# Token scales stored as rows of 512 B after a transpose, not as columns of 4 B numbers

**Trace summary.** How to read it: one execution, slowest core, us unless ns; L and a number is a source line. 1 busy time by engine, 2 the same in 40 slices (tenths; PEclk the granted TensorE clock), 3 DMA queues, 4 the chain that set the end, 5 groups by cost and what they waited for, 6 DMA issues and landing times.

```text
span 3228.1 us, 47328 instructions; the slowest of 8 cores (3185.1 to 3228.1 us)
## 1 busy us (share of the span) xinstructions
PE 2888.3 (89%) x15204; PEld 1438.9 (45%) x15204; DVE 2221.4 (69%) x2814; ACT 1607.1 (50%) x2005; POOL 811.6 (25%) x1231
## 2 busy tenths in 40 slices
PE   5678877887788779978999999999999999999997
PEld 2444444444444445433444444444444444444443
DVE  0434556634346554499888888988888898888880
ACT  2344333344433323255566556656665665656563
POOL 0000000000001000013344434434443443344331
PEclk9889999998899889999999999999999999999999
DMA  7699799998979998334564665556466656646556
GB/s 133 91 146 141 110 124 161 138 141 112 145 119 143 111 146 92 61 72 118 149 168 154 167 170 151 169 155 173 147 169 167 161 162 161 176 142 166 154 146 171
DMA packets 250244, 458.44 MB, mean 142 GB/s; under 512 B 91008, under 2 KB 95360, under 8 KB 241808
## 3 DMA queue, kind: packets, MB, share of 16 engines
q1 hardware_dynamic: 235520, 415.56, 61.6%
q0 software_dynamic: 14480, 39.85, 7.2%
HBM read 352.52 MB, written 92.31 MB: 138 GB/s over the span
## 4 chain that ended last, share of the span: by engine, by line
PE 62%; DMA 18%; DVE 9%; issue 6%; ACT 3%; POOL 0%; SPq 0%; DVEq 0%; another core or an unknown queue 0%; ACTq 0%; POOLq 0%
PE ps L695 23%; PE ps L660 21%; DMA stage<-w1t 9%; DMA stage<-w2t 8%; PE ps L630 5%; PE ps L615 4%; PE ps L538 4%; PE ps L558 3%; DVE HI L922 2%; DMA WkS<-wk 1%; DVE H L887 1%; DVE H L881 1%; DVE hs L864 1%; PE ps L547 1%; ACT ob L1068 1%
## 5 line engine op out<-in xcount | busy, mean ns | idle before, releaser
L660 PE MATMUL ps<-XQ,w1r 128*128 128x512 bf16 x4096 | 931.7, 381 | 23.4 <-DVE hs L864 21.3
L695 PE MATMUL ps<-w2r,HQ 128*128 128x512 fp8e4 x4096 | 931.0, 380 | 15.0 <-ACT ob L1068 13.7
L1029 ACT ACTIVATE H<-H,convb,tapw 128x512 f32<-128x512 f32 x512 | 388.6, 806 | 590.6 <-DVE H L887 590.5
L660 PEld LDWEIGHTS ps<-XQ,w1r 128*128 128x128 fp8e4 x4096 | 400.9, 98 | 506.0 <-issue 34.6
L695 PEld LDWEIGHTS ps<-w2r,HQ 128*128 128x128 bf16 x4096 | 398.9, 98 | 506.0 <-issue 37.4
L864 DVE TENSOR_TENSOR hs<-ps,sxb 128x1024 f32<-128x1024 f32 x256 | 312.1, 1219 | 193.6 <-PE ps L660 191.7
L476 POOL COPY hs<-carry 128x4 f32<-128x4 f32 x256 | 207.6, 811 | 607.9 <-DVE H L887 558.2
L881 DVE SCALAR_TENSOR_TENSOR H<-hs,tapa 128x512 f32<-128x512 f32 x512 | 359.8, 743 | 0.0
L887 DVE SCALAR_TENSOR_TENSOR H<-hs,tapb,H 128x512 f32<-128x512 f32 x512 | 359.8, 743 | 0.0
L455 POOL TENSOR_SCALAR small<-small 128x1 f32<-128x1 f32 x64 | 17.4, 271 | 1251.3 <-DVE small L813 1189.5
L538 PE MATMUL ps<-Wv,XT 128*128 128x512 bf16 x1024 | 256.9, 401 | 78.3 <-ACT PT L973 64.9
(11 more groups left out here) (100 smaller groups left out, 2347.9 us busy)
## 6 DMA issues: line engine op xcount, KB each, us to landing
w2r<-w2q_s SPq DMA_DIRECT2D x256, 512.0 KB, 3.6
w1r<-w1q_s SPq DMA_DIRECT2D x256, 256.0 KB, 3.2
xres<-x SPq DMA_DIRECT2D x64, 512.0 KB, 19.7
x_s<-x2b SPq DMA_DIRECT2D x64, 512.0 KB
stage<-w1t SPq DMA_DIRECT2D x32, 1024.0 KB, 19.8
stage<-w2t SPq DMA_DIRECT2D x32, 1024.0 KB, 20.0
ob<-x_s POOLq DMA_DIRECT2D x64, 512.0 KB, 7.2
y<-ob SPq DMA_DIRECT2D x64, 512.0 KB, 5.7
```

Source lines behind the costliest of these rows:

```text
L660: mm = e.matmul(bank(2 * half + c), w1r[n % 6][:, cd * 256 + c * 128:cd * 256 + (c + 1) * 128], XQ[u % 2][:, cd * 512:(cd + 1) * 512], sta ...
L695: mm = e.matmul(bank(4 + 2 * q + h), HQ[:, k * 512 + tok:k * 512 + tok + 128], w2r[m % 4][:, c * D + h * 512:c * D + (h + 1) * 512], start ...
L1029: e.activation(hslot(2 * P + c), hslot(2 * P + c), AF.Silu, bias=convb[:, ch:ch + 1], scale=tapw[:, ch:ch + 1]).then_inc(S["aSilu"], 1)
```

**Timings so far.**

| | before |
|---|---|
| time, median of 3 runs | 3238.88 us (3234.51 to 3437.92) |
| the profiled execution | 3229.6 us, span 3228.1 us |
| spans of the cores | 3185.1 to 3228.1 us |
| PE, DVE, ACT busy | 89%, 69%, 50% of the span |
| DMA packets | 250244, of them 91008 under 512 B |
| PE busy, 100 to 1200 us | 870 of 1100 us |

**Computes.**

```python
def act_quant(x):                       # one scale for each token
    scale = 127.0 / clip(max(abs(x), axis=-1), 1e-05)
    return clip(round(x * scale), -128, 127) / scale
def weight_quant(w):                    # ternary weights
    scale = 1.0 / clip(mean(abs(w)), 1e-05)
    return clip(round(w * scale), -1, 1) / scale
bit_linear = lambda x, w: act_quant(x) @ weight_quant(w).T

w = softmax(where(causal, (x @ Wq) @ (x @ Wk).T / sqrt(1024), -inf))
x = layernorm(x + w @ (x @ Wv))         # x: 32 x 2048 x 1024, f32
h = bit_linear(x, w1)                   # w1: 4096 x 1024
h = silu(depthwise_conv1d(h, conv_w, conv_b))
x = layernorm(x + bit_linear(h, w2))
```

**Change tried.** After every fourth tile, four columns of `sxa` are transposed in one TensorE instruction into a PSUM bank of the ring (4 partitions x 128 numbers), ScalarE copies them to a small buffer `sxrow`, and SP stores them as four rows of 512 B, where it stored one column of 128 numbers of 4 B for each tile. Fifteen such units go through the ring, two tiles after their last tile at the earliest; the sixteenth is made at the start of the feed-forward stage in bank 4. `sxrow` lies where the slots of `H` come to lie later, so VectorE waits for the last stores before it writes there.

```diff
@@ -97,7 +97,8 @@
     b = t // 2 + 1
     means = [("S", s[1], 0) for s in weight_steps()[t - 1] if s[0] == "mean"] if t else []
     return (([] if t % NTS else values_of(t))
-            + ([("Q", b, 2 * (t % 2) + k) for k in range(2)] if 2 * b < NT else []) + means)
+            + ([("Q", b, 2 * (t % 2) + k) for k in range(2)] if 2 * b < NT else []) + means
+            + ([("C", t // 4 - 1, 0)] if t % 4 == 2 and t >= 6 else []))
 
 
 def build_program():
@@ -197,6 +198,7 @@
     QT = [at(f"QT{k}", ND * 256, BF16, oD + 32768 + 4096 * k) for k in range(2)]
     xb = [at(f"xb{k}", D, BF16, oD + 40960 + 2048 * k) for k in range(2)]
     colsum = at("colsum", 16, F32, oD + 45056)
+    sxrow = [at(f"sxrow{k}", 128, F32, oD + 45056 + 512 * (k + 1)) for k in range(2)]
     V = at("V", NTS * D, BF16, oD + 49152)
     xb0 = [at(f"xb0{k}", D, BF16, oD + 49152 + 28672 + 2048 * k) for k in range(2)]
     xres = [at(f"xres{k}", D, F32, oE + 4096 * k) for k in range(8)]
@@ -233,9 +235,9 @@
         return (xb0 if t < AHEAD else xb)[t % 2]
 
     stage_sems = (
-        "pRing pS pA pF1 pX pTm pBc pF2 "
+        "pRing pS pA pC pF1 pX pTm pBc pF2 "
         "vW vC vS vL vU vTern vMean vE vT vM vF vQ "
-        "aInit aRing aS aN aAbs aX aSilu aMag aSq aQ aYe aYs aY "
+        "aInit aRing aC aS aN aAbs aX aSilu aMag aSq aQ aYe aYs aY "
         "gInit gN gFill gSave gClr gM gY").split()
     S = {n: es.enter_context(nc.semaphore(n)) for n in stage_sems}
     NSLOT = {"c": 4, "wq": 1, "wk": 2, "wv": 2, "xr": 8, "x2o": 2, "xqo": 2,
@@ -298,8 +300,6 @@
                 w.wait_ge(S["vU"], 6 * t + 6)
                 e.dma_start(d_xq[t * 128:(t + 1) * 128, :], xq2[t % 2][:, :]
                             ).then_inc(slot("xqo", t)[0], 16)
-                e.dma_start(d_sx[t * 128:(t + 1) * 128].unsqueeze(1), sxa[:, t:t + 1]
-                            ).then_inc(slot("sxo", t)[0], 16)
 
             def load_stage(step):
                 kind, second, p = step
@@ -319,6 +319,14 @@
                 w.wait_ge(S["vTern"], 3 * m + 3)
                 e.dma_start((d_w2q if second else d_w1q)[p], w8[m % 2][:, :]
                             ).then_inc(slot("pst", m)[0], 16)
+
+            def store_scales(u):
+                if u < NU - 1:
+                    w.wait_ge(*evicted(("C", u, 0)))
+                else:
+                    w.wait_ge(S["aC"], 1)
+                e.dma_start(d_sx[512 * u:512 * (u + 1)].rearrange("(q p) -> q p", p=128),
+                            sxrow[u % 2][0:4, :]).then_inc(slot("sxo", u)[0], 16)
 
             def load_tokens(u):
                 if u >= 2:
@@ -336,8 +344,7 @@
             def load_scales(u):
                 if u >= 2:
                     w.wait_ge(S["vE"], NP * (u - 1))
-                t = min(4 * u + 4, NT - 1)
-                for k in (t - 1, t):
+                for k in (u, min(u + 1, NU - 1)):
                     w.wait_ge(*slot("sxo", k))
                 if u == NU - 1:
                     w.wait_ge(DS["zr"][1], 16)
@@ -369,6 +376,8 @@
             for t in range(NT):
                 if t >= 2:
                     store_x2(t - 2)
+                if t % 4 == 3 and t >= 7:
+                    store_scales(t // 4 - 1)
                 if t + 7 < NT:
                     load_xres(t + 7)
                 for step in WSTEPS[t]:
@@ -401,6 +410,8 @@
             for n in range(LAST):
                 if n == 1:
                     store_x2(NT - 1)
+                if n == 7:
+                    store_scales(NU - 1)
                 if 6 <= n + 5 < PAIRS:
                     load_w1(n + 5)
                 u, k = divmod(n, NP)
@@ -581,6 +592,10 @@
                                      Pb[:, c * 128:(c + 1) * 128], identB[:, :])
                 return mm
 
+            def c_unit(u, b):
+                w.wait_ge(S["vU"], 6 * (4 * u + 3) + 2)
+                return e.transpose(bank(b)[0:4, 0:128], sxa[:, 4 * u:4 * u + 4], identF[:, :])
+
             def ring(units):
                 for u in units:
                     r = RING_NO[u]
@@ -596,6 +611,8 @@
                         mm = x_unit(u[1], b)
                     elif u[0] == "S":
                         mm = s_unit(u[1], b)
+                    elif u[0] == "C":
+                        mm = c_unit(u[1], b)
                     else:
                         mm = p_unit(u[1], u[2], b)
                     mm.then_inc(S["pRing"], 1)
@@ -683,7 +700,7 @@
                 w.wait_ge(S["aQ"], 8 * u + c0 + 1)
                 w.wait_ge(*slot("w2", m))
                 if m == 0:
-                    w.wait_ge(S["vL"], 5 * NT)
+                    w.wait_ge(S["aC"], 1)
                     w.wait_ge(S["aX"], NP)
                 for c in range(4):
                     k = 4 * c0 + c
@@ -724,6 +741,9 @@
                     first_token(n)
                 if n == 0:
                     values(NT - 1)
+                if n == 6:
+                    w.wait_ge(S["vL"], 5 * (NT - 1) + 2)
+                    c_unit(NU - 1, 4).then_inc(S["pC"], 1)
                 for v in scales_of(n):
                     token_maxima(v, n)
                 if n >= LAG:
@@ -876,6 +896,9 @@
                 q = 2 * P
                 if q >= RING:
                     w.wait_ge(S["vQ"], (q - RING) // 4 + 1)
+                if P == 11:
+                    w.wait_ge(*slot("sxo", NU - 2))
+                    w.wait_ge(*slot("sxo", NU - 1))
                 for c in range(2):
                     ch = (q + c) % NH
                     e.scalar_tensor_tensor(
@@ -953,6 +976,9 @@
                     r = RING_NO[u]
                     w.wait_ge(S["pRing"], r + 1)
                     src = bank(6 + r % 2)
+                    if u[0] == "C":
+                        scales_row(u[1], 6 + r % 2).then_inc(S["aRing"], 1)
+                        continue
                     if u[0] == "V":
                         i = u[1] % NTS
                         dst = V[:, i * D + u[2] * 512:i * D + (u[2] + 1) * 512]
@@ -972,6 +998,11 @@
                         src = src.bitcast(BF16)[:, 0:n]
                     e.copy(dst, src).then_inc(S["aRing"], 1)
 
+            def scales_row(u, b):
+                if u >= 2:
+                    w.wait_ge(*slot("sxo", u - 2))
+                return e.copy(sxrow[u % 2][0:4, :], bank(b)[0:4, 0:128])
+
             def exponent(t):
                 n = 128 * (t % NTS + 1)
                 w.wait_ge(S["vS"], 3 * t + 3)
@@ -1095,6 +1126,9 @@
                     magnitudes(n - 2)
                 if 0 <= n - 1 < PAIRS:
                     silu(n - 1)
+                if n == 6:
+                    w.wait_ge(S["pC"], 1)
+                    scales_row(NU - 1, 4).then_inc(S["aC"], 1)
                 for u, g in quant_of(n):
                     convert(u, g)
                 for yt in pass_ended(n):
```

**Forecast.** The prediction took weight loads, delayed by scale stores in their queue, to bound the attention stage. It summed 3239 - 125 + 15 to about 3130 us, between 3035 and 3225, with 0.63 on faster by over 2%.

**Outcome.** The edit saved 5.2% of the run time.

The changed kernel took 3070.63 us (median), the kernel before 3237.84 us in the same comparison; the ratio is 0.9475, with a 95% interval of 0.9437 to 0.9513. That is 167 us less. The profiled execution has a span of 3053.3 us where it had 3228.1 us.

The account below looks back on a forecast made before the run.

Parts of the forecast that it names:

- What bounds the stage: Attention stage: weight loads, not arithmetic, end last; two stage loads hold 40.5% and 36.8% of the chain, 500 to 800 us.
- That the scale stores delay those loads: Attention stage: the 64 scale stores, in the same queue, seem a good part of what delays the weight loads.
- the rival: Attention stage: eight cores' reads slow the flow, 4 B packets cost about 0.1 us each; 3215 us; within 2% got 0.34.
- The price of a packet: Behind a scale store: 0.75 us a packet, 6 us of each engine per tile, some 300 us of queue time freed.
- That sharing the queue is what hurts: Attention stage: scale stores delay weight loads standing in the same queue; removing them frees some 300 us of queue time.
- The gain, 125 us: 100 to 1200 us: gain capped by TensorE's 230 us idle time, a good half of which stays; put at 125 us.
- the softmax and the ring of two banks: Attention stage: softmax and the two PSUM banks hold a good half of TensorE's 230 us idle time, and stay.
- the range: Whole kernel: time predicted between 3035 and 3225 us, around 3130 us.
- The cost of the transposes, 15 us: Attention stage: 16 small transposes with an eviction each, about 15 us set against the gain.
- The feed-forward stage keeps its time: After attention: the change acts only up to about 1300 us; the sum has no term for later stages.

**Why the prediction was right, and where it was not.**

The main cause of the gain: a column store sends 128 numbers of 4 B, each a packet of its own, to 512 B of DRAM side by side, and so many writes to so small a stretch hold up the larger packets that follow on all 16 DMA engines, for several microseconds a tile. With such a store to scratch added to the changed kernel, everything else kept, the kernel took 3339.15 us against 3328.91 us of the kernel before (ratio 1.0006): the whole gain was gone. With the same 128 packets of 4 B sent 512 B apart instead it took 3036.79 us (0.9119).

**What bounds the stage: right.** The prediction said that loads of the feed-forward weights, not arithmetic, end last in the attention stage. They held 77% of the chain from 500 to 800 us before; after, they don't appear among its lines, four PE lines have 79%, and a load lands in 8.0 us instead of 19.8 us.

**That the scale stores delay those loads: right, the rival was wrong.** The rival was that reads of eight cores at once made the flow slow, with the 4 B packets only riding in it at 0.1 us each and a time of 3215 us. With the 128 numbers sent 512 B apart all the reads stay and the packets are the same in number and size, and a load of weights lands in 7.8 us, against 21.6 us with the numbers side by side.

**The price of a packet: a fair size for the store, but the wrong packets and a wrong reason.** The prediction took an estimate of 0.75 us for a 4 B packet from the slow stretch behind one store, 6 us of each engine per tile. As what one store costs the engines this is of the right size: the queue's packet time fell by 9,540 us, or 9 us of each of 16 engines per tile. But the 4 B packets don't take that time. They are recorded with a median of 9 ns and took 379 us in all; in this the rival, which held them cheap, was nearer. The time was in packets of 2 to 8 KB that came after them: 2,104 of these took longer than 2 us from 100 to 1200 us before, and 3 after; with the column store alone put back it was 2,355 of them, with the same numbers sent 512 B apart 2. Nor does it go with 4 B packets as such: 8,192 of them, 512 B or 64 B apart, cost nothing that can be measured (3036.79 and 3038.13 us, against 3037.12 us with as many packets of 512 B). Nor does it go with the number of packets, which the change cut as well. The price hangs on how close together they land: nothing at 16 B apart, 1.8 hundredths of the time at 8 B apart (0.9279 against 0.91 of the kernel before), 9 hundredths when packed. A wrong rule was read off one good measurement; the forecast came out because in this change the packets became few, large and far apart at once.

The Trainium skill, "DMA: Bandwidth & Descriptors", section Specifications, gives 512 B as the least transfer for line rate and has the engine read, modify and write below it. For small writes that lie apart no cost to the kernel shows here: with 128 rows of 512 B a tile and with 4 B at the start of each such row the kernel took the same time (3037.12 and 3036.79 us). Small writes crowded together did cost, and a read before each write would fit that, but no run here shows one.

**That sharing the queue is what hurts: not borne out.** The prediction put the delay to loads and stores standing in one queue. With the packed column issued by ScalarE, in a queue of its own, one execution took 3376.34 us, no better than with SP's queue (3339.15 us), and the weight loads, still in SP's queue, landed in a median of 20.2 to 23.1 us on the three cores where that is seen. The Trainium skill, "DMA: Bandwidth & Descriptors", section "Issuing engines are not separate DMA queues", says that the DMAs of all issuers run on the same 16 engines, so that another issuer saves only the time to issue; these landing times agree.

**The gain, 125 us: too small.** This is the mis-sized term; the trace gives 174.4 us up to the end of attention. The prediction capped it by PE's idle time from 100 to 1200 us, 230 us, and left over half of that to the softmax and the ring of two banks. In the same window 88 us of idle time stayed. Over the span, 155.7 us of idle time went, and another 19.1 us came from matmuls that ran faster: the granted clock from 100 to 1200 us rose from 0.91 to 0.96. Up to 1400 us it stood at 0.50, the lower of its two levels (1.2 of 2.4 GHz), for 229 us before and for 61 us after. It fell there where PE had stood idle for microseconds: busy for 0.00 us in each microsecond from 112 to 115 us before, 0.50 from 114 us on. This gap is still there in the changed kernel (PE idle from 113 to 116 us, 0.50 from 116 us on); others are gone. The prediction had no term for the clock.

**That the time fell inside the range: in part luck.** The gain and the cost were both off, and the gain the more. The range went down to 3035 us, 0.937 of the time before. Four cores of the changed kernel ran from 899 to 1060 us at a granted clock of 0.81; the four that did not took 3028.4 to 3033.3 us, just below the range's lower end. On the chips of the later runs the changed kernel with a harmless store added took 0.91 of the kernel before, which lies below the range.

**The cost of the transposes, 15 us: too large.** Sixteen matmuls of 0.273 us are 4.4 us of PE, sixteen copies of 0.251 us are 4.0 us of ScalarE, and ScalarE waited 6.5 us for them in all, 5.3 us of that once. What they add to the span isn't separated from the rest.

**The feed-forward stage keeps its time: right.** From the residual of the last token tile to the end it took 1863.0 us before and 1862.7 us after.

Left open: whether a piece of 64 B that many writes share, or the length of the whole stretch, is what counts, since both changed together below 16 B apart (eight to 64 B is also 1 KB in all, sixteen is 512 B); by what means the crowded writes hold the packets behind them; and why the kernel before took about 3330 us on the chips of the later runs and 3238 us in the first comparison.

**What to carry to other kernels.**

A column of one number per partition, stored to consecutive addresses in DRAM, is a tiny transfer that can cost microseconds of all DMA engines: price it by what flows in the microseconds behind it, not by its bytes and not by the time of its own packets. Turning it into rows by a transpose costs a quarter of a microsecond of TensorE for four columns; where nobody needs the numbers side by side, numbers stored 64 B apart cost nothing in these runs either, though reading them back from such places was not run. And when a change alters the number, size and addresses of packets together, a run that keeps two of them and alters the third says which one paid.

**What the runs showed that was not expected.**

- Packets alike in number and size, in the same queue and place, took the kernel to 3036.79 us when 512 B apart and to 3339.15 us when packed. From 4 to 8 to 16 numbers in 64 B the ratio goes from 0.91 to 0.9279 to 1.0006 and the landing of a weight load from 8.1 to 8.5 us to 14.2 and to 21.6 us, while 1 and 4 numbers differ by nothing that shows in the time: the loss isn't proportional. A slack of the DMA engines that takes up the smaller delays would fit that; it wasn't measured by itself.
- The packets that do the harm are short in the trace (4 B, 9 ns), and the harm shows as time of other packets: with the packed column, packets of 4 KB of the next load took up to 11.8 us.
- A high DMA share doesn't mean moving bytes: 100 to 1200 us showed 0.94 and 133 GB/s before, 0.46 and 146 GB/s after.
- The store of the 128 numbers may land in 5.5 us (16 B apart) instead of 2.2 us (64 B apart), in each of 64 tiles, and the kernel doesn't notice (0.9106 and 0.9095 of the kernel before).
